# Vision tower on one core: the attention loop written out, and the expert steps rearranged

## The diff under test

In attention, `periods` runs all 38 bodies as written-out code; the loop on the engines is gone. In the experts, VectorE copies the row of b2 of the tile's expert, `b2_of`, where it copies W1, with the expert number that it reads there, and the addition of b2 no longer reads the number. The second product, the addition and the output each run one step later, and `hidT` has four buffers in place of two.

```diff
--- before.py
+++ after.py
@@ -1529,12 +1529,7 @@
 
         def periods(eng, body):
 
-            for q in range(-3, RING):
-                body(q, q % RING)
-            with eng.Fori(1, nquad // RING - 1) as k:
-                for ring in range(RING):
-                    body(RING * k + ring, ring)
-            for q in range(nquad - RING, nquad + 3):
+            for q in range(-3, nquad + 3):
                 body(q, q % RING)
 
         def tiles_of_experts(dve):
@@ -1791,10 +1786,11 @@
         w1, b1, w2, b2 = weights
         b1_col = sb("b1_col", [P, E * FC])
         w1_of = [sb(f"w1_of{i}", [D, FF]) for i in range(2)]
+        b2_of = [sb(f"b2_of{i}", [P, D]) for i in range(4)]
         target = [sb(f"target{i}", [P, 1], I32) for i in range(RINGT)]
         rows = [sb(f"rows_c{i}", [P, ROW]) for i in range(RINGT)]
         tT = [sb(f"tT_c{i}", [D, P]) for i in range(2)]
-        hidT = [sb(f"hidT{i}", [P, FF]) for i in range(2)]
+        hidT = [sb(f"hidT{i}", [P, FF]) for i in range(4)]
         ffn = [sb(f"ffn{i}", [P, D]) for i in range(2)]
         res = [sb(f"res_c{i}", [P, D]) for i in range(2)]
         t_ps = [ps(f"t_ps{i}", [P, 512]) for i in range(2)]
@@ -1803,8 +1799,8 @@
 
 
         weights_in = dma["weights_in"][0]
-        b1_turned, b1_made, w1_made, t_turned, tT_made, h_mm, hidT_made, o_mm, ffn_made, res_made, target_made, res_seen = sems(
-            "b1_turned b1_made w1_made t_turned tT_made h_mm hidT_made o_mm ffn_made res_made target_made res_seen")
+        b1_turned, b1_made, w1_made, b2_made, t_turned, tT_made, h_mm, hidT_made, o_mm, ffn_made, res_made, target_made, res_seen = sems(
+            "b1_turned b1_made w1_made b2_made t_turned tT_made h_mm hidT_made o_mm ffn_made res_made target_made res_seen")
 
         row_in, out_put = dma["row_in"], dma["out_put"]
 
@@ -1860,6 +1856,8 @@
             e = dve.value_load(tile_expert[0:1, bass.ds(j, 1)], min_val=0, max_val=E - 1)
             at_least(dve, h_mm, j - 1)
             nc.vector.tensor_copy(w1_of[r % 2][:, :], w1[:, bass.ds(e * FF, FF)]).then_inc(w1_made, 1)
+            at_least(dve, ffn_made, j - 3)
+            nc.vector.tensor_copy(b2_of[r % 4][:, :], b2[:, bass.ds(e * D, D)]).then_inc(b2_made, 1)
 
         expert = {}
 
@@ -1878,9 +1876,9 @@
         def gelu(act, j, r):
             e = act.value_load(tile_expert[0:1, bass.ds(j, 1)], min_val=0, max_val=E - 1)
             act.wait_ge(h_mm, j + 1)
-            at_least(act, o_mm, j - 1)
+            at_least(act, o_mm, j - 3)
             for c in range(FC):
-                ins = nc.scalar.activation(hidT[r % 2][:, c * P:(c + 1) * P], h_ps[r % 2][:, c * P:(c + 1) * P],
+                ins = nc.scalar.activation(hidT[r % 4][:, c * P:(c + 1) * P], h_ps[r % 2][:, c * P:(c + 1) * P],
                                            ACT.Gelu_apprx_tanh, bias=b1_col[:, bass.ds(e * FC + c, 1)])
             ins.then_inc(hidT_made, 1)
 
@@ -1889,15 +1887,15 @@
             pe.wait_ge(hidT_made, j + 1)
             at_least(pe, ffn_made, j - 1)
             for c in range(FC):
-                ins = pe.matmul(o_ps[r % 2][:, 0:D], hidT[r % 2][:, c * P:(c + 1) * P],
+                ins = pe.matmul(o_ps[r % 2][:, 0:D], hidT[r % 4][:, c * P:(c + 1) * P],
                                 w2[:, bass.ds(e * (FC * D) + c * D, D)], start=(c == 0), stop=(c == FC - 1))
             ins.then_inc(o_mm, 1)
 
         def add_b2(dve, j, r):
-            e = dve.value_load(tile_expert[0:1, bass.ds(j, 1)], min_val=0, max_val=E - 1)
             dve.wait_ge(o_mm, j + 1)
             at_least(dve, res_made, j - 1)
-            nc.vector.tensor_tensor(ffn[r % 2][:, :], o_ps[r % 2][:, 0:D], b2[:, bass.ds(e * D, D)], ALU.add).then_inc(ffn_made, 1)
+            dve.wait_ge(b2_made, j + 1)
+            nc.vector.tensor_tensor(ffn[r % 2][:, :], o_ps[r % 2][:, 0:D], b2_of[r % 4][:, :], ALU.add).then_inc(ffn_made, 1)
             dve.wait_ge(ffn_made, j + 1)
             if not isinstance(j, int) or j >= 2:
                 dve.wait_ge(out_put[r % 2], 8 * (j - r % 2))
@@ -1919,7 +1917,7 @@
 
         @block.gpsimd
         def _(pool):
-            steps(pool, [(put, 6)])
+            steps(pool, [(put, 7)])
             for i in range(2):
                 pool.wait_ge(out_put[i], 8 * tiles)
 
@@ -1928,12 +1926,12 @@
             pe.wait_ge(weights_in, 64)
             pe.transpose(o_ps[0][:, 0:E * FC], b1[:, :], ident[0:E * FC, 0:E * FC]).then_inc(b1_turned, 1)
             pe.wait_ge(b1_made, 1)
-            steps(pe, [(hidden, 4), (turn_t, 3), (load_expert, 5), (output, 5)])
+            steps(pe, [(hidden, 4), (turn_t, 3), (load_expert, 6), (output, 6)])
 
         @block.vector
         def _(dve):
             dve.wait_ge(weights_in, 64)
-            steps(dve, [(keep_target, 2), (choose_w1, 3), (copy_t, 3), (add_b2, 5)])
+            steps(dve, [(keep_target, 2), (choose_w1, 3), (copy_t, 3), (add_b2, 6)])
 
 
 
```

## The program it belongs to

```python
# attention, per sequence of L = 145 tokens, H = 8 heads of HD = 16
scores = jnp.einsum('bqhd,bkhd->bhqk', q, k) / jnp.sqrt(jnp.float32(HD))
attn = jax.nn.softmax(scores, axis=-1)
o = jnp.einsum('bhqk,bkhd->bqhd', attn, v).reshape(b, s, d) @ Wo + bo
h = _layernorm(x + o, ln1_g, ln1_b)
t = h.reshape(b * s, d)
# routing: each token has one expert of E = 8
probs = jax.nn.softmax(t @ gate_W + gate_b, axis=-1)
idx = jnp.argmax(probs, axis=-1)
gw = jnp.max(probs, axis=-1)
# experts
hid = jax.nn.gelu(jnp.einsum('nd,edf->enf', t, W1) + b1[:, None, :])
out_all = jnp.einsum('enf,efd->end', hid, W2) + b2[:, None, :]
out = jnp.einsum('ne,end->nd', jax.nn.one_hot(idx, E, dtype=t.dtype), out_all) * gw[:, None]
# the caller adds this to its input, as the residual
```

## The kernel as it stood

| what | value |
|---|---|
| time, median of 3 runs (lowest to highest) | 4204.49 us (4197.13 to 4205.1) |
| the profiled execution's own time | 4206.55 us |
| its span in the trace | 4204.8 us |
| TensorE busy | 3551.2 us, 84% |
| VectorE busy | 2912.7 us, 69% |
| ScalarE busy | 2537.2 us, 60% |
| GpSimd busy | 2189.8 us, 52% |
| mean granted TensorE clock | 0.94 of full speed |
| instruction fetches (queue q8) | 159 packets, 2.61 MB |

### Profiler output for the unedited kernel

The page is one execution under the profiler, slowest core; times in us unless marked ns, Lnnn a source line. Parts: engine busy times, 40 slices in busy tenths (PEclk is TensorE's granted clock), DMA queues, the critical chain, the costliest instruction groups (busy, mean ns, idle before and its releaser), DMA issues. The chain is left out here.

```text
span 4204.8 us, 91587 instructions
## 1 busy us (share of the span) xinstructions
PE 3551.2 (84%) x29335; PEld 1812.5 (43%) x29336; DVE 2912.7 (69%) x3982; ACT 2537.2 (60%) x4742; POOL 2189.8 (52%) x1574
## 2 busy tenths in 40 slices
PE   7995888888888888888888874899999999986998
PEld 4661222222222222222222221566666666665787
DVE  4443999999999999999999984344544444434555
ACT  2343777777777777777777762455545555533444
POOL 0002777777777777777777771133323333333444
PEclk9996999999999999999999995898989989978999
DMA  6531011111111111111111102011111111102222
GB/s 264 227 130 21 9 13 15 16 14 13 13 13 13 13 13 13 13 17 15 13 13 13 13 9 74 20 36 37 36 36 37 37 36 37 34 30 73 79 79 68
DMA packets 479950, 173.24 MB, mean 41 GB/s; under 512 B 403118, under 2 KB 464849, under 8 KB 475504
## 3 DMA queue, kind: packets, MB, share of 16 engines
q1 hardware_dynamic: 458976, 127.30, 14.1%
q0 software_dynamic: 14128, 38.06, 2.5%
q10 hardware_dynamic: 6624, 4.75, 0.4%
HBM read 120.32 MB, written 52.16 MB: 41 GB/s over the span
## 5 line engine op out<-in xcount | busy, mean ns | idle before, releaser
L509 POOL TENSOR_TENSOR hc<-h_ring,c_st 128x870 f32<-128x870 f32 x688 | 1288.8, 1876 | 513.4 <-DVE h_ring L501 446.3
L501 DVE TENSOR_TENSOR_SCAN h_ring<-a,dx_ps 128x870 f32<-128x870 f32 x688 | 1353.0, 1967 | 130.7 <-DVE dx_ps L494 120.7
L445 PE MATMUL dx_ps<-dtx,spread 32*128 32x435 f32 x2752 | 693.8, 581 | 346.4 <-DVE h_ring L501 346.0
L486 ACT ACTIVATE a<-dt_ps,a_neg 128x432 f32<-128x432 f32 x1376 | 778.2, 618 | 260.7 <-PE dt_ps L445 253.1
L494 DVE TENSOR_TENSOR dx_ps<-dx_ps,b_st 128x870 f32<-128x870 f32 x688 | 720.3, 1047 | 79.0 <-PE dx_ps L445 79.0
L445 PE MATMUL dt_ps<-dt,spread 32*128 32x435 f32 x2752 | 746.9, 582 | 0.7 <-POOL dt L569 0.4
L1281 DVE TENSOR_REDUCE mx<-s_ps 128x4 f32<-128x580 f32 x320 | 243.7, 762 | 556.5 <-PE s_ps L1250 555.6
L445 PEld LDWEIGHTS dx_ps<-dtx,spread 32*128 32x128 f32 x2752 | 208.4, 184 | 826.4 <-DVE h_ring L501 731.8
L1356 POOL TENSOR_TENSOR oT<-o_sb,rec 128x290 f32<-128x290 f32 x128 | 99.8, 802 | 513.9 <-ACT rec L1348 513.9
L476 PE MATMUL y_ps<-hc,gather 128*32 128x435 f32 x2752 | 328.6, 549 | 16.6 <-POOL hc L509 16.6
L1250 PE MATMUL s_ps<-k_sb,q_sb 32*128 32x145 f32 (+1 forms) x4096 | 267.2, 314 | 41.7 <-ACT p_tail L1309 22.5
(11 more groups left out here) (292 smaller groups left out, 5930.8 us busy)
## 6 DMA issues: line engine op xcount, KB each, us to landing
slab<-in_x_dram SPq DMA_DIRECT2D x11, 4992.0 KB, 18.1
rows_c<-rows SPq DMA_DIRECT2D x152, 129.0 KB, 2.0
h<-outb SPq DMA_DIRECT2D x43, 217.5 KB, 2.0
hT<-h SPq DMA_DIRECT2D x32, 290.0 KB, 3.1
h<-proj SPq DMA_DIRECT2D x129, 71.5 KB, 3.6
h_again<-proj SPq DMA_DIRECT2D x129, 71.5 KB, 3.6
proj<-res POOLq DMA_DIRECT2D x11, 832.0 KB, 11.4
hW<-h SPq DMA_DIRECT2D x32, 256.0 KB, 3.2
```

The lines of the kernel that those rows point to most:

```text
L445: return pe.matmul(out, spread[32 * r:32 * (r + 1), q, :, :].rearrange("d e n -> d (e n)"), src[32 * r:32 * (r + 1), :], start=True, stop= ...
L486: nc.scalar.activation(a[r][:, k, :, 1:L], dt_ps[:, k, 0:T].rearrange("d (g l) -> d g l", g=G)[:, :, 1:L], ACT.Exp, scale=a_neg[:, l, 4 * ...
L501: nc.vector.tensor_tensor_scan(h[r][:, :, :].rearrange("p k t -> p (k t)"), a[r][:, :, :, :].rearrange("p k g l -> p (k g l)"), u, 0.0, AL ...
L509: nc.gpsimd.tensor_tensor(hc[r][:, :, :], h[r][:, :, :], c_st[l][:, :].rearrange("p (o t) -> p o t", o=1).broadcast_to([P, 2, T]), ALU.mul ...
```

## Forecast, written ahead of the run

It took TensorE to bound attention, VectorE and TensorE together the experts. 4204 - 8 (jumps) - 4 (refill, registers) - 12 (expert read) + 1 (later product) = 4181 us; range 4150 to 4203 us, 8 times in 10.

## Measured

The kernel now needs 1.3% less time.

| what | value |
|---|---|
| time before, median of 4 runs (lowest to highest) | 4201.81 us (4197.13 to 4205.1) |
| time after, median of 4 runs (lowest to highest) | 4153.59 us (4146.52 to 4168.86) |
| ratio after to before, 95% interval | 0.9869 (0.9844 to 0.9894) |
| the profiled execution's own time, and its span | 4146.52 us, 4144.9 us |
| TensorE busy | 3509.5 us, 85% |

The kernel is 1.31% faster (1.06% to 1.56%); by the medians it is 48 us, 1.15%, inside that interval. The two traces lie 59.9 us apart, as the profiled execution of the kernel after is the fastest of its four and that of the kernel before, 4206.55 us, is slower than all four of its own. They put the gain in two stages. From the first turning (transpose) of the maxima in attention (L1291) to the last, 1062.4 us became 1018.8, which is 43.6 less.

What follows compares the result with a forecast made beforehand.

Steps and rivals of the forecast that it cites:

- no fetch stall: Attention, loop over quads written out: no fetch stall expected, as the bodies around the loop, already written out, show none.
- The cost of a jump: Attention, TensorE's loop over quads: each jump back costs 2.14 + 0.23 - 0.82 = 1.55 us; five jumps, 8 us saved.
- The 4 us for refill and register work: Attention loop: refill of the other engines and register work that becomes constants, 4 us saved on top of the jumps.
- The forecast for a step of the expert stage: Experts, VectorE: 0.31 us read removed, b2 copy of about 0.2 us and two waits added; net 0.08 us, 152 steps, 12 us.
- The second product of the experts: Experts: running the second product a step later moves little but adds about 1 us at the end.
- The way to a slower kernel: Experts, VectorE: b2 copy and waits cost 0.15 us more a step than the read, 23 us; 4215 us; slower by over 0.2%: 0.11.

## Review

### Why the prediction was right on the side and wrong on the size

The main cause of the measured gain is that TensorE's program no longer jumps back in attention. Each jump left TensorE idle for about 2 us, and for a while behind it the granted clock fell from full speed to half, so that the products of the quad took 36.6 us and not 30.9. A quad (four sequences) with a jump took 38.5 to 39.8 us, one at full clock without a jump 31.9 us, and there were five jumps. With the attention loop put back alone the kernel took 4178.47 us and not 4153.59, so attention is worth 25 us by the medians; the traces give five jumps 30 us. The second, smaller cause is the read of the expert number that VectorE no longer makes ahead of the bias add: the expert stage became 21.9 us shorter.

- **That the kernel would be faster was right, and so was the place.** TensorE set the pace in attention, its jump was the cost, and the written-out program brought no fetch stall. The forecast was 4181 us and the measured time 4153.59, inside the range of 4150 to 4203, but the gain was 48 us and not 23.
- **The cost of a jump was wrong, and this is the step that failed.** The prediction took a jump for its idle time alone, 1.55 us, 8 us for five. The idle time was about right: in a quad with a jump, 38.90 us wide, TensorE was idle for 2.32 us, in a plain one of 31.95 us for 1.10. Missing were the 5.7 us by which the products behind the jump ran slower (36.58 us busy, not 30.85). Against the mean quad of the kernel after, 33.1 us, the five took 30 us more, where 8 were forecast. With the attention loop put back alone the five slow quads were there again. With five pauses of 4.6 to 4.9 us in TensorE's program and no jump at all, the kernel took 4192.01 us, and the products of such a quad took 5.4 to 6.8 us longer. With TensorE alone written out and every other engine still in its loop it took 4156.83 us, and the quads of 38.5 us and more were gone. A page that gives busy time hides this: TensorE counts as busy while it runs at half clock, so the lost time stands under busy and not under idle.
- **The 4 us for refill and register work were not found.** Looped quads at full clock took 31.91 us and written-out ones 31.88, and with the loops of the other engines kept the time was 4156.83 us, 3 us from that of the changed kernel, and the intervals overlap.
- **In the experts the mechanism was right and the size was off.** The forecast for a step of the expert stage was that VectorE saves a read of 0.31 us and spends 0.2 us on a copy of b2 and a little on two waits, 0.08 us net. Measured over the stage, the add waited 42.7 us less and the copies of b2 took 18.0 us, 0.28 and 0.12 us a step, so 0.16 net. The mis-sized term is the copy: it takes 0.22 us, but the next copy starts 0.13 us behind its start. The stage became 21.9 us shorter where 12 - 1 = 11 us were forecast.
- **The second product of the experts, which the change runs one step later, was put down as 1 us of loss.** With that part alone undone the time was the same, 4153.25 us, and the stage 6.3 us longer in the trace; so no loss was seen, and whether it is a gain stays open.
- **The way to a slower kernel did not come about.** It needed the copy of b2 and its waits to cost VectorE more than the read; they cost less than half of it.

The Trainium skill, "Runtime: NRT & Kernel Launch", section "Instruction fetch mechanics", says that a taken branch to a target outside the small window of fetched instructions makes the engine wait for a fetch. The trace agrees as far as it goes: before the first product behind each jump TensorE sat idle on issue for 1.65 to 2.19 us, and in the kernel after, without the jump, not at all. That the wait is the fetch itself no row here shows.

What stays open: ten of the 24 quads are at a lower clock and take 34.6 to 36.1 us even written out, and it is likely by their number that runs of one kernel differ (4146.52 us at a mean granted clock of 0.950, 4168.86 at 0.944). What starts those was not tried; in the trace each fall comes 2.0 to 3.0 us behind the end of a wait of 0.82 us for ScalarE, but the 14 quads that keep full clock have that wait too. That the cost goes with the number of jumps is not shown by the times: with twelve quad bodies in TensorE's loop, one jump in place of five, the kernel took 4172.75 us, 19 more than written out, though its trace, of the fastest run, has only one quad of 38.5 us or more. Nor was it tried how long an idle time has to be: 0.94 us did not bring the half clock here, and the idle time at a jump did, ten times in ten in the two traces with five jumps each. Whether 2 us of idle time without a jump would do the same is not shown; 4.6 to 4.9 us did.

### What to carry to other kernels

Where TensorE sets the pace, price a pause of it as its idle time plus the slower products behind it: compare the width, the busy time and the granted clock of a repeated unit with the pause and one without, and don't read the idle time alone. A loop's jump is such a pause, so it can pay to write out TensorE's program; here the programs of the other engines could have stayed loops. To put more work between its jumps gave less than was hoped: 4172.75 us with one jump, 4178.47 with five, 4153.59 with none. When an instruction is added to an engine that has a tight chain, take its price from start to start of its neighbours, not from its length.

### What the runs showed of the hardware that was not expected

- About 2 us of idle TensorE, in a stream that was busy for 30.85 us of a plain quad's 31.95, was followed by a stretch at half clock that cost 5.7 us in a quad: nearly three times the idle time.
- Pauses of 4.6 to 4.9 us cost not much more behind them, 5.4 to 6.8 us of slower products.
- 44 semaphore increments in TensorE's program left it idle for 4.7 us, and 20 for 0.94 us. In the trace they follow one another 0.15 us apart, and the first ones, for some 2.3 us, run beside earlier products (the increments begin at 2919.5 us, and the last of these products ends at 2921.9), so the idle time does not grow in proportion.
